# The last stage of a graph network in two blocks: gathered rows kept in HBM slot by slot, then closed and scattered chunk by chunk

**Profiler page.** How to read it: one execution, slowest core, us unless ns; L and a number is a source line. 1 busy time by engine, 2 the same in 40 slices (tenths; PEclk the granted TensorE clock), 3 DMA queues, 4 the chain that set the end, 5 groups by cost and what they waited for, 6 DMA issues and landing times. The chain is left out here.

```text
span 8923.6 us, 89935 instructions
## 1 busy us (share of the span) xinstructions
PE 3209.4 (36%) x15623; PEld 2723.1 (31%) x15623; DVE 5861.3 (66%) x17577; ACT 3253.3 (36%) x7082; POOL 5331.2 (60%) x5334
## 2 busy tenths in 40 slices
PE   6881000211111166665777555555000003333200
PEld 1330000211111056665777555555000003333200
DVE  8999765766666567776777688887444437777500
ACT  5763122433333344443454366665000013333200
POOL 4000776777777677775655243331677777777677
PEclk9995555555555578887566555555555555565555
DMA  5110298111111145554666432222111124444211
GB/s 183 43 34 12 45 182 139 26 25 25 25 25 25 26 133 163 166 163 157 222 232 235 145 99 98 91 98 74 42 44 44 45 76 119 122 122 122 76 46 39
DMA packets 533109, 845.64 MB, mean 95 GB/s; under 512 B 216525, under 2 KB 230077, under 8 KB 526350
## 3 DMA queue, kind: packets, MB, share of 16 engines
q1 hardware_dynamic: 347422, 613.62, 22.1%
q0 software_dynamic: 171216, 202.13, 9.4%
q10 hardware_dynamic: 14112, 26.50, 1.6%
HBM read 376.59 MB, written 478.83 MB: 96 GB/s over the span
## 5 line engine op out<-in xcount | busy, mean ns | idle before, releaser
L1166 POOL DMA_INDIRECT e_other<-X,index x392 | 396.0, 1010 | 702.1 <-DVE e_pay L1401 519.6
L2328 PE MATMUL e_turned<-ident,e_own_x 128*128 128x128 f32 x196 | 54.6, 434 | 1751.5 <-ACT e_own_x L2240 1751.5
L2943 POOL DMA_INDIRECT e_got<-G,index x392 | 412.7, 1053 | 373.1 <-DVE e_state L2997 194.9
L2328 PEld LDWEIGHTS e_turned<-ident,e_own_x 128*128 128x128 f32 x196 | 35.1, 217 | 1764.3 <-ACT e_own_x L2240 904.8
L280 POOL DMA_INDIRECT T<-slot_at,home_row x393 | 439.6, 1119 | 180.8 <-issue 135.6
L1166 POOL DMA_INDIRECT e4d_other<-X,index x392 | 376.2, 960 | 201.8 <-issue 118.2
L3455 POOL DMA_INDIRECT e4s_mine<-XA,index x392 | 409.2, 1044 | 130.9 <-issue 119.1
L3458 POOL DMA_INDIRECT e4s_other<-X,index x392 | 415.3, 1060 | 119.4 <-issue 119.4
L1840 POOL DMA_INDIRECT e_mine<-T,index x392 | 404.4, 1032 | 133.4 <-issue 117.6
L2472 POOL DMA_INDIRECT e_got<-X,index x392 | 411.4, 1049 | 119.5 <-issue 119.5
L3475 POOL DMA_INDIRECT out_rows<-e4s_out,index x392 | 381.3, 973 | 162.4 <-issue 119.2
(11 more groups left out here) (695 smaller groups left out, 14552.2 us busy)
## 6 DMA issues: line engine op xcount, KB each, us to landing
XA<-e_n_xa SPq DMA_DIRECT2D x49, 1056.0 KB, 5.1
SUMS<-e_state SPq DMA_DIRECT2D x49, 1056.0 KB, 5.4
e4s_n_xa<-XA SPq DMA_DIRECT2D x49, 1056.0 KB, 6.5
X<-e_n_row SPq DMA_DIRECT2D x49, 576.0 KB
T<-sort_blank_rows POOLq DMA_DIRECT2D x98, 276.0 KB
T<-pl_row SPq DMA_DIRECT2D x98, 272.0 KB, 9.6
X<-pl_x ACTq DMA_DIRECT2D x98, 264.0 KB
e_n_x<-X SPq DMA_DIRECT2D x49, 528.0 KB
```

The costliest lines, as they stand in the source:

```text
L1166: gp.indirect_dma_start(out=other[:, h, j, :], out_offset=None, in_=others[:, :], in_offset=bass.IndirectOffsetOnAxis(ap=index_of(g, s, 1, ...
L2943: gp.indirect_dma_start(out=got[:, h, j, :], out_offset=None, in_=g.G2[:, :], in_offset=bass.IndirectOffsetOnAxis(ap=index_of(g, s, 1, n, ...
```

**Starting point.**

| | before |
|---|---|
| median of 3 runs | 8926.46 us (8925.29 to 8930.46) |
| profiled execution, its own time | 8925.31 us |
| span of the profile | 8923.6 us |
| busy: GpSimd (POOL) | 5331.2 us (60%) |
| busy: Vector (DVE) | 5861.3 us (66%) |
| busy: TensorE matmul (PE) / Scalar (ACT) | 3209.4 us (36%) / 3253.3 us (36%) |
| mean busy of the 16 DMA engines, 7490 to 8290 us | 0.41 to 0.43 |
| the same, 8376 to 8923 us | 0.15 |

**Reference program.**

```python
def _L3_gnn_ref(x, edge_index, edge_attr, batch_id, W, a):
    src = jnp.concatenate([src0, dst0, loop])
    dst = jnp.concatenate([dst0, src0, loop])
    xt = x @ W
    e_all = jnp.concatenate([e_contrib, e_contrib, zeros])
    logits = jax.nn.leaky_relu((xt @ a_src)[src] + (xt @ a_dst)[dst] + e_all, NEG_SLOPE)
    m = jax.ops.segment_max(logits, dst, num_segments=num_nodes)
    z = jnp.exp(logits - m[dst])
    att = z / jax.ops.segment_sum(z, dst, num_segments=num_nodes)[dst]
    return jax.ops.segment_sum(att[:, None] * xt[src], dst, num_segments=num_nodes)
...
x = _layernorm(x + _L0_gnn_ref(...)); x = _layernorm(x + _L1_gnn_ref(...)); x = _layernorm(x + _L2_gnn_ref(...))
x = _layernorm(x + _L3_gnn_ref(x, edge_index, edge_attr_16, batch0, L3_gnn_W, L3_gnn_a))
```

**Modification.** The last stage becomes two blocks. The new `finish_nodes` (names e4n) gathers the rows of all chunks and stores them slot by slot in two new tables, MINS and OTHS, while it makes the dense pass over all nodes. `finish_edges` then loads the chunks from these tables with plain DMAs, sums and closes the edges as before, and GpSimd scatters each chunk from SBUF as soon as it is made; OUTS and its reload are gone. The node helpers move unchanged into the new block.

Besides, in all edge stages many increments of semaphores on Vector and Scalar instructions are dropped where nothing waits for that instruction alone, those of seven of the eight running sums of a chunk among them, and the first convolution's edge work follows two rounds later behind its dense pass, which gains a round and a second PSUM bank.

```diff
-RUN_STEPS = " ".join(f"run{j} head{(j - 1) % J}" for j in range(J))
+RUN_STEPS = " ".join((f"run{j} " if j == J - 1 else "") + f"head{(j - 1) % J}" for j in range(J))
...
-                        acc.done(v.scalar_tensor_tensor(out=state[:, h, j, 0:D], in0=before[:, 0:D], scalar=ex[:, b, 0, j:j + 1],
-                                                        in1=pay[:, j, :], op0=ALU.mult, op1=ALU.add), f"run{j}")
+                        step = v.scalar_tensor_tensor(out=state[:, h, j, 0:D], in0=before[:, 0:D], scalar=ex[:, b, 0, j:j + 1],
+                                                      in1=pay[:, j, :], op0=ALU.mult, op1=ALU.add)
+                        if j == J - 1:
+                            acc.done(step, f"run{j}")
...
-    name, s, W, RING, SKEW = "e1", 1, D + 1, 4, 4
+    name, s, W, RING, LEAD = "e1", 1, D + 1, 4, 2
+    SKEW = 4 + LEAD
...
+def finish_nodes(nc, g, out_rows, sem):
+
+    name, s, RING, SKEW = "e4n", 0, 4, 4
+    W = D + 2
...
+        mine, other = sb("mine", [P, RING, J, 2 * W]), sb("other", [P, RING, J, W])
...
+                def body(*c):
+                    if c[0]:
+                        n, h = c[0].n, c[0].slot
+                        if begun(c[0], RING):
+                            sp.wait_ge(n_y_made.sem, n_y_made.after(n - RING, 1))
+                            sp.nop(nofuse=True)
+                        sp.dma_start(xa[:, h, :, :, :].rearrange("p q j k -> p q (j k)"), pair_rows(g.XA, n, 2 * W)).then_inc(xa_loaded[h], 16)
+                    if c[4]:
+                        n, b = c[4].n, c[4].slot % 2
+                        sp.wait_ge(n_out_made.sem, n_out_made.after(n))
+                        sp.nop(nofuse=True)
+                        if isinstance(n, int) and n == NCH - 1:
...
+                    if c[1]:
+                        n, h = c[1].n, c[1].slot
+                        sp.wait_ge(gathered[h], (c[1].k + 1) * 32 * J)
+                        sp.nop(nofuse=True)
+                        sp.dma_start(slot_rows(g.MINS, n), flat(mine[:, h, :, :])).then_inc(kept[h], 16)
+                        sp.dma_start(slot_rows(g.OTHS, n), flat(other[:, h, :, :])).then_inc(kept[h], 16)
...
+                def gather(c0):
+                    n, h, k = c0.n, c0.slot, c0.k
+                    if k:
+                        gp.wait_ge(kept[h], k * 32)
+                    gp.nop(nofuse=True)
+                    for j in range(J):
+                        gp.indirect_dma_start(out=mine[:, h, j, :], out_offset=None, in_=g.XA[:, :],
+                                              in_offset=bass.IndirectOffsetOnAxis(ap=index_of(g, s, 0, n, j), axis=0)
+                                              ).then_inc(gathered[h], 16)
+                        gp.indirect_dma_start(out=other[:, h, j, :], out_offset=None, in_=g.X3[:, :],
+                                              in_offset=bass.IndirectOffsetOnAxis(ap=index_of(g, s, 1, n, j), axis=0)
+                                              ).then_inc(gathered[h], 16)
+                unrolled(NCH, 0, gather)
...
+                def body(*c):
+                    if c[3]:
+                        node_norm(c[3])
+                    if c[1]:
+                        node_sums(c[1])
+                    if c[3]:
+                        node_out(c[3])
+                    if c[2]:
+                        for q in range(2):
+                            node_y(c[2], q)
...
-    name, s, RING, LEAD = "e4s", 0, 4, 3
-    SKEW = 6 + LEAD
+    name, s, RING, SKEW = "e4s", 0, 4, 5
...
+                def rows(c0, *_):
                     if c0:
                         n, h = c0.n, c0.slot
-                        sp.wait_ge(filed[h], c0.k * 16 * J)
-                        sp.nop(nofuse=True)
-                        sp.dma_start(flat(out[:, h, :, :]), slot_rows(g.OUTS, n)).then_inc(reloaded[h], 16)
-                stages(sp, NCH, RING, 1, reload)
+                        if begun(c0, RING):
+                            sp.wait_ge(sums_dve.sem, sums_dve.after(n - RING, "q1"))
+                            sp.nop(nofuse=True)
+                            sp.wait_ge(kept_act.sem, kept_act.after(n - RING))
+                            sp.nop(nofuse=True)
+                        sp.dma_start(flat(mine[:, h, :, :]), slot_rows(g.MINS, n)).then_inc(loaded[h], 16)
+                        sp.dma_start(flat(other[:, h, :, :]), slot_rows(g.OTHS, n)).then_inc(loaded[h], 16)
+                stages(sp, NCH, RING, SKEW, rows)
...
-                def gather(c0):
-                    n, h, k = c0.n, c0.slot, c0.k
-                    if begun(c0, RING):
-                        gp.wait_ge(sums_dve.sem, sums_dve.after(n - RING, "q1"))
-                        gp.wait_ge(kept_act.sem, kept_act.after(n - RING))
+                def scatter(c0):
+                    n, h = c0.n, c0.slot
+                    gp.wait_ge(out_made.sem, out_made.after(n))
                     gp.nop(nofuse=True)
                     for j in range(J):
-                        gp.indirect_dma_start(out=mine[:, h, j, :], out_offset=None, in_=g.XA[:, :],
-                                              in_offset=bass.IndirectOffsetOnAxis(ap=index_of(g, s, 0, n, j), axis=0)
-                                              ).then_inc(gathered[h], 16)
-                        gp.indirect_dma_start(out=other[:, h, j, :], out_offset=None, in_=g.X3[:, :],
-                                              in_offset=bass.IndirectOffsetOnAxis(ap=index_of(g, s, 1, n, j), axis=0)
-                                              ).then_inc(gathered[h], 16)
-                unrolled(NCH, 0, gather)
-                gp.wait_ge(sums_dve.sem, sums_dve.after(NCH - RING, "q1"))
-                gp.wait_ge(kept_act.sem, kept_act.after(NCH - RING))
-                gp.indirect_dma_start(out=mine[:, FIX.slot, 0, :], out_offset=None, in_=g.XA[:, :],
-                                      in_offset=bass.IndirectOffsetOnAxis(ap=g.index[s][:, 0, T:], axis=0)).then_inc(own_row, 16)
-                gp.wait_ge(n_stored[0], (len(range(0, NCH, 2)) + 1) * 16)
-                gp.wait_ge(n_stored[1], len(range(1, NCH, 2)) * 16)
-
-                def scatter(c0, c1):
-                    if c1:
-                        n, h, k = c1.n, c1.slot, c1.k
-                        gp.wait_ge(reloaded[h], (k + 1) * 16)
-                        gp.nop(nofuse=True)
-                        for j in range(J):
-                            gp.indirect_dma_start(out=out_rows[:, :],
-                                                  out_offset=bass.IndirectOffsetOnAxis(ap=index_of(g, s, 2, n, j), axis=0),
-                                                  in_=out[:, h, j, :], in_offset=None,
-                                                  bounds_check=N - 1, oob_is_err=False).then_inc(filed[h], 16)
-                unrolled(NCH, 1, scatter)
+                        gp.indirect_dma_start(out=out_rows[:, :],
+                                              out_offset=bass.IndirectOffsetOnAxis(ap=index_of(g, s, 2, n, j), axis=0),
+                                              in_=out[:, h, j, :], in_offset=None,
+                                              bounds_check=N - 1, oob_is_err=False).then_inc(filed[h], 16)
+                    if n == NCH - RING:
+                        gp.wait_ge(sums_dve.sem, sums_dve.after(n, "q1"))
+                        gp.wait_ge(kept_act.sem, kept_act.after(n))
+                        gp.indirect_dma_start(out=mine[:, FIX.slot, 0, :], out_offset=None, in_=g.XA[:, :],
+                                              in_offset=bass.IndirectOffsetOnAxis(ap=g.index[s][:, 0, T:], axis=0)).then_inc(own_row, 16)
+                unrolled(NCH, 0, scatter)
...
-                        v.wait_ge(out_kept[h], c.k * 16)
+                        v.wait_ge(filed[h], c.k * 16 * J)
...
         attend_edges(nc, g, "e4d", 1, "edge", g.X3, g.XA, sem)
+        finish_nodes(nc, g, out, sem)
         finish_edges(nc, g, out, sem)
```

More of the change, by code:

```diff
@@ L1438, in running_sums @@
                                                          in1=pay[:, j, part], op0=ALU.mult, op1=ALU.add)
-                            acc.done(run, f"run{j}" if kind == "edge" else f"run{j}_{q}")
+                            if kind == "heads":
+                                acc.done(run, f"run{j}_{q}")
+                            elif j == J - 1:
+                                acc.done(run, f"run{j}")
                         if kind == "edge":
@@ L1924, in products @@
                     need("prod")
-                    dve.done(v.tensor_reduce(tmp[:, 0, :], big[:, 0, :, :], AX.X, ALU.add), "dot")
+                    v.tensor_reduce(tmp[:, 0, :], big[:, 0, :, :], AX.X, ALU.add)
                     v.wait_ge(gathered[h], (c.k + 1) * 32 * J)
@@ L2019, in running_sums @@
                     need("flags")
[L2020 to L2024, removed]
+                    v.tensor_tensor_scan(state[:, h, :, D], ex[:, b, 0, :], ex[:, b, 1, :],
```

(118 more changed lines are left out.)

407 lines of the change are left out of this document (211 added, 196 removed).

**Effect.** Slower: a run takes 1.4% more time than it did.

| | before | after |
|---|---|---|
| median | 8925.88 us (8915.82 to 8930.46) | 9052.9 us (9046.05 to 9063.25) |
| ratio | | 1.0144, 95% interval 1.0131 to 1.0157 |
| profiled span | 8923.6 us | 9045.4 us |
| start of the last stage (its first gather) | 7301.7 us | 7353.2 us |
| from there to the end | 1621.9 us | 1692.2 us |

What follows compares the result with a forecast made beforehand. GpSimd was taken to bound the last stage, Vector its new second block. 1027 + 20 + 650 made 1697 us against 1624, +73; less 20 for the earlier edits, net about +53: 8979 us, range 8910 to 9040.

Steps and rivals of the forecast that it cites:

- The last stage's sum: Last stage after the split into two blocks: 1697 us together against 1624 before, +73 us.
- Its two blocks: Last stage: first block 1027 us of gathers plus 20 for last stores and change of block; second block 650 us.
- Gathers with only the node operations beside them: Last stage, first block: gathers still bound it, at 1.31 us each, 1027 us.
- Vector's round in the second block: Last stage, second block: Vector's chain takes 12.2 us a chunk, 49 chunks, 598 us.
- That Vector and not the scatters paces this block: Last stage, second block: Vector's chain sets the pace, not a chunk's 8 scatters at about 10.5 us.
- the last term: Earlier edits, increments dropped and two rounds of lead in the first convolution: a gain of 20 us.
- The rival that was named: Last stage: Vector below the scatters' 10.5 us, gathers shed contention; stage 1590 us, kernel 8870 us; faster overall given 0.17.

**Why the direction was right and the size wrong.**

**The main cause, in two parts.** The change costs 127 us (8925.9 to 9052.9), 121.8 us between the two profiled executions. 70 us are the last stage's: the edges' Vector work, which used to hide under the gathers, now stands in a block of its own where Vector sets the pace. 51.5 us arose ahead of the last stage: longer code in front of it moved the second convolution's loop in Vector's instruction stream to a place where every turn fetches instructions anew. That put 63.5 us of waits on Vector and made that stage's gathers 62.6 us longer; 8 us gained ahead of them and 3 us behind them leave 51.5. With only the last stage split in two, the kernel took 9001.1 us against 8923.8. With the whole change and 16 one-column memsets ahead of the second convolution's loop it took 8978.3 against 8923.8.

**The last stage's sum came out, in part by luck: 1697 us forecast, 1692 measured (+73 and +70).** Its two blocks were off in opposite ways. The first, up to Vector's first memset of the second block (8368.9 us), took 1016 us where 1027 for the gathers and 20 for the change of block were forecast; the second took 676 us instead of 650.
- Gathers with only the node operations beside them: 1.31 us each and 1027 us forecast, 1.28 us and 1004 us measured. They shed more of the contention with Vector than expected.
- Vector's round in the second block: 12.2 us a chunk forecast (the last full edge round of the kernel before gave 12.0; the 0.2 more had no reason given), 12.9 measured. Of the difference 31.9 us / 49 = 0.65 us is a wait at the turn of the loop, which the single round that I read, at the end of its loop, could not show.
- That Vector and not the scatters paces this block was right: one scatter a chunk instead of eight left a round at 12.5 us, while cutting three Vector operations to one column shortened the stage by 75 us.

**The step that failed is the last term: a gain of 20 us granted to the earlier edits (dropped increments, two rounds of lead in the first convolution).** Instead, everything ahead of the last stage became 51.5 us slower. The term rested on the first convolution, whose gathers hardly wait for Vector. It left out the second, where GpSimd waited 194.9 us for Vector's running sums in the kernel before already, so that what holds Vector up there holds up the stage. And it did not ask what code in front of a loop does to the loop. In the second convolution, where one increment changed and nothing else, the gathers went from 716.7 to 779.3 us, GpSimd's wait for Vector's running sums from 194.9 to 254.9 us, and the instruction queue moved 50 packets instead of 12.

The gain itself was also below 20 us. Up to the second convolution's first gather the changed kernel is 8 us ahead (4207.1 against 4215.0 us). It began the first convolution's gathers 3.6 us earlier, took 10.8 us more for them (1057.0 against 1046.2), and 15 us less from there to the next stage's.

**It is the place and not the edits.** 16 memsets ahead of that loop, with all edits kept, brought the gathers back to 712.5 us and the packets to 11. 207 memsets in the kernel before, which put its loop where the changed kernel has it, took the gathers to 778.5 us, the packets to 53, and the kernel from 8923.8 to 8993.8 us.

The Trainium skill, Runtime: NRT & Kernel Launch, section Instruction fetch mechanics, states that instructions come in blocks of 256 of which two are held, and that a taken branch to an instruction outside them stalls for a fetch. The second convolution's waits fit this: by that rule a loop of 271 touches two blocks or three by its place, 16 instructions of place ended the waits, and the second wait, two operations behind the head, would be the edge of a block. Where the edges lie on the chip no run shows; counted from the start of the program as built, the loop touches two blocks at the slow place as well as 16 instructions on. The last block's loop of 320 instructions fetched 59 packets at each of the places that it had in four kernels, and no run here shows a place that ends that, so how far the rule holds for it stays open.

**The rival that was named** (Vector falling under the scatters' pace and the gathers shedding their contention, 8870 us) came in its second half only: the gathers fell from 1060 to 974 ns. Dropping the increments left Vector at 12.9 us a chunk, and even without the waits at the turn at 12.2, above the scatters' 10.5.

**What to carry to other kernels.**

Work that hides under a bottleneck is free; before moving it into a block of its own, read its bare round from the trace and compare it with what shares the new block. Then ask of any edit that adds or removes instructions what loops stand behind it on the same engine: an unchanged stage can lose 8 us a turn. The sign is idle time put down to "issue" at the first operation of a loop's body, together with more packets on the instruction queue; some cheap instructions ahead of the loop show whether it is the place. The packets alone say little: the last stage of the kernel before moved 59 of them, and at the head of its loop Vector waited 53.8 us for Scalar and none on "issue".

**What the runs showed of the hardware.**

- A turn of the second convolution's loop cost Vector about 6 us at its head and 2 us two operations on (47.8 and 15.7 us in eight turns), or nothing, by 16 instructions of place. 0.41 MB came in 50 packets, 8 KB each.
- The kernel before already had such waits elsewhere: in the attention stage that begins at 5069 us, Vector sat idle 32.4 us in eight turns at the first operation of the loop's body, a wait that its profile showed before anything was changed (Vector's group, busy us, mean ns; idle us and releasers):

```profile
L1309 DVE TENSOR_REDUCE e_small<-e_squares 128x8 f32<-128x512 f32 (+1 forms) x50 | 33.4, 668 | 33.8 <-issue 32.4 <-ACT e_squares L1636 1.4
```

- In the changed kernel's last block the waits come to 21.6 to 32.4 us in all, and were there at every place tried.
- An indirect DMA's time on GpSimd depends on which operation Vector runs beside it. The last stage's gathers took 1060 ns on the mean with node and edge operations, 974 with the node operations alone, 940 at the least. In the latter case only the two multiplications of 128x1024 lengthened them: 1127 ns on the mean beside one, 945 beside none.
